# Spreading softmax reciprocals through scratch memory instead of TensorE, with V ahead of k and q later

## What was changed

- The reciprocals `rc` of each half of the tokens are written to a scratch tensor `kept` in DRAM and read back with each row repeated over its 16 partitions, into `rbs`; VectorE multiplies by `rbs`. The products `rb0` and `rb1`, and VectorE's cast and combination that made `rcs`, are gone, except for the second half of the last batch.
- The channels inside q and k are reordered (the host permutes the rows of `W_in`), so that one DMA issue spreads four heads' worth of every fourth partition: four issues for q and four for k.
- V0 moves from group 1 to group 0, ahead of k0; V1 from group 2 to group 1; q0 behind S; q1 from group 1 to group 2. The orders on ScalarE and VectorE follow; q's narrowing casts come behind the exps of group 2. wo1 stays between y0 and y1.

```diff
-PLACE = {0: ["M", "k0", "k1", "rb1"], 1: ["A", "q0", "S", "q1", "V0"], 2: ["QA", "wo0", "rb0", "V1", "PM"],
-         3: ["y0", "wo1", "y1"]}
+PLACE = {0: ["bo", "M", "V0", "k0", "k1"], 1: ["A", "V1", "S", "q0"], 2: ["QA", "q1", "wo0", "PM"], 3: ["y0", "wo1", "y1"]}
...
+        rc = sb("rc", [C, 2, 2 * CH])
+        rbs = sb("rbs", [C, 2, HALF])
+        kept = nc.dram_tensor("kept", (2 * C, 2 * CH), F32, kind="Internal").ap()
...
+            def keep_recips(at, j):
+                past(sp, rden_done, at, 2, 0, j + 1)
+                sp.dma_start(kept[C * j:C * j + C], rc[:, j]).then_inc(rc_kept[j], 16)
+
+            def load_recips(at, j):
+                past(sp, rc_kept[j], at, 16, 0, 16)
+                rows = kept[C * j:C * j + C].rearrange("(h r) q -> h (r q)", r=D)[:, 0:HALF]
+                sp.dma_start(rbs[:, j], rows[:, None, :].to_broadcast([H, D, HALF])).then_inc(rb_in[j], 16)
...
                 back = at.b() >= 0 and at.b() > 0
+                if back:
+                    keep_recips(before(at), 1)
                 if at.b() >= 0 and has_front(at):
                     wait_use(sp, misc_ready, at, "M", 1)
                     load_turned(at.b(1))
+                if back:
+                    load_recips(before(at), 1)
                 if more:
                     past(sp, mbias_ready, at, 1, 1, 1)
                     load_rows(at.b(2))
                 if back and at.b(-2) >= 0:
                     store(at)
+                if has_front(at) and at.b() >= 0:
+                    if at.b() == 0:
+                        sp.wait_ge(zeroed_act, 2)
+                    past(sp, cast_k, at, 2, 1, 2)
+                    for h in range(HR):
+                        sp.dma_start(Kz[n][h::HR, h, :], kb[h::HR, :]).then_inc(k_spread[n], 16)
+                if more and at.b() >= 0:
+                    wait_use(sp, misc_ready, at, "V1", 1)
+                    load_g(at.b(2))
+                if at.b() >= 0:
+                    keep_recips(at, 0)
+                    load_recips(at, 0)
                 if has_front(at):
-                    if at.b() >= 0:
-                        if at.b() == 0:
-                            sp.wait_ge(zeroed_pool, 1)
-                            sp.wait_ge(zeroed_act, 2)
-                        past(sp, cast_k, at, 2, 1, 2)
-                        for h in range(H):
-                            sp.dma_start(Kz[n][D * h:D * h + D, h % HR, :], kb[D * h:D * h + D, :]).then_inc(k_spread[n], 16)
-                    else:
+                    if at.b() < 0:
                         sp.wait_ge(zeroed_act, 1)
+                    if at.b() == 0:
+                        sp.wait_ge(zeroed_pool, 1)
                     evicted(sp, at, "q1")
-                    for h in range(H):
-                        sp.dma_start(Qz[n][D * h:D * h + D, h % HR, :], qs[D * h:D * h + D, :]).then_inc(q_spread[n], 16)
-                if more:
+                    for h in range(HR):
+                        sp.dma_start(Qz[n][h::HR, h, :], qs[h::HR, :]).then_inc(q_spread[n], 16)
+                if at.b() < 0:
                     wait_use(sp, misc_ready, at, "V1", 1)
-                    if at.b() < 0:
-                        sp.wait_ge(g_split, 2)
-                    load_g(at.b(2))
+                    sp.wait_ge(g_split, 2)
+                    load_g(1)
...
+                    evict_v(at, 0)
                     evict_k(at, 0)
                     evict_k(at, 1)
                     narrow_k(at, 0)
...
                 layer0(at, "A")
                 exps(at, 1, 1)
                 if more:
+                    evict_v(at, 1)
+                exps(at, 1, 2, 3)
+                layer0(at, "S")
+                if more:
                     evict_q(at, 0)
-                exps(at, 1, 2, 3)
-                if more:
-                    evict_q(at, 1)
-                layer0(at, "S")
-                if more:
-                    narrow_q(at, 0)
-                    evict_v(at, 0)
-                    narrow_q(at, 1)
                 raw(at, 0)
                 exps(at, 2, 0)
                 layer0(at, "QA")
+                if more:
+                    evict_q(at, 1)
                 exps(at, 2, 1, 2, 3)
                 if more:
-                    evict_v(at, 1)
+                    narrow_q(at, 0)
+                    narrow_q(at, 1)
                 exps(at, 3, 0, 1, 2)
...
-                nc.vector.reciprocal(rc[:], DN[:, 0:2 * CH]).then_inc(rden_done, 1)
-                past(dve, rden_done, at, 2, 0, j + 1)
-                nc.vector.tensor_copy(rch[:], rc[:]).then_inc(rc_high, 1)
-                past(dve, rc_high, at, 2, 0, j + 1)
-                nc.vector.scalar_tensor_tensor(out=rcs[:], in0=as32(rch[:]), scalar=lower, in1=rc[:], op0=ALU.mult,
+                nc.vector.reciprocal(rc[:, j], DN[:, 0:2 * CH]).then_inc(rden_done, 1)
+
+            def last_recips():
+                dve.wait_ge(rden_done, 2 * B)
+                nc.vector.tensor_copy(rch[:], rc[:, 1]).then_inc(rc_high, 1)
+                dve.wait_ge(rc_high, 1)
+                nc.vector.scalar_tensor_tensor(out=rcs[:], in0=as32(rch[:]), scalar=lower, in1=rc[:, 1], op0=ALU.mult,
                                                op1=ALU.add).then_inc(rc_split, 1)
 
-            def normalise(at, j, body_at):
-
-                src = take(dve, body_at, f"rb{j}")
+            def normalise(at, j):
+
                 past(dve, raw_out, at, 2, 0, j + 1)
-                nc.vector.tensor_tensor(On[:, j], On[:, j], src[:], ALU.mult).then_inc(out_sem(body_at, f"rb{j}"), 1)
-
-            def high_od(at, j, body_at):
-
-                evicted(dve, body_at, f"rb{j}")
+                past(dve, rb_in[j], at, 16, 0, 16)
+                nc.vector.tensor_tensor(On[:, j], On[:, j], rbs[:, j], ALU.mult).then_inc(normalised, 1)
+
+            def last_normalise():
+                src = take(dve, LAST, "rb1")
+                dve.wait_ge(raw_out, 2 * B)
+                nc.vector.tensor_tensor(On[:, 1], On[:, 1], src[:], ALU.mult).then_inc(out_sem(LAST, "rb1"), 1)
+
+            def high_od(at, j):
+
+                past(dve, normalised, at, 2, 0, j + 1)
                 nc.vector.tensor_copy(Odh[:, j], On[:, j]).then_inc(od_high, 1)
...
-                if back:
-                    normalise(before(at), 1, at)
                 if more:
                     mask_rows(at)
                 if back and at.b(-2) >= 0:
                     norm(before(at))
-                if back:
-                    high_od(before(at), 1, at)
+                if more:
+                    front(at, "V0")
                 if back and at.b(-2) >= 0:
                     scale_out(before(at))
                 maxima(at, 2)
+                if back:
+                    normalise(before(at), 1)
+                if more:
+                    front(at, "V1")
                 layer0(at, "S")
+                if back:
+                    high_od(before(at), 1)
+                recips(at, 0)
                 layer0(at, "turn")
-                if more:
-                    front(at, "V0")
-                recips(at, 0)
+                maxima(at, 3)
                 if back:
                     tail(at, 0)
-                normalise(at, 0, at)
-                maxima(at, 3)
-                if more:
-                    front(at, "V1")
                 layer0(at, "PM")
+                normalise(at, 0)
                 if not is_last(at):
-                    high_od(at, 0, at)
+                    high_od(at, 0)
+                if more:
+                    maxima(following(at), 0)
+                if back:
+                    tail(at, 1)
                 if at.b() == 0:
                     dve.wait_ge(wo_in, 16)
                     nc.vector.tensor_copy(WOh[:], WO[:]).then_inc(wo_high, 1)
                     dve.wait_ge(wo_high, 1)
                     nc.vector.tensor_tensor(WOl[:], WO[:], as32(WOh[:]), ALU.subtract).then_inc(wo_rest, 1)
-                if more:
-                    maxima(following(at), 0)
-                if back:
-                    tail(at, 1)
                 if more and has_front(following(at)):
                     high_g(following(at))
 
...
-                        if name == "rb0":
-                            broadcast(at, 0, at)
-                        elif name == "rb1":
-                            if back:
-                                broadcast(before(at), 1, at)
-                            else:
+                        if name == "bo":
+                            if not back:
                                 front(at, "bo")
                         elif name in BACK:
                             if back:
```

More of the change, by code:

```diff
@@ L30 @@
 AX_X = mybir.AxisListType.X
-PLACE = {0: ["M", "k0", "k1", "rb1"], 1: ["A", "q0", "S", "q1", "V0"], 2: ["QA", "wo0", "rb0", "V1", "PM"],
-         3: ["y0", "wo1", "y1"]}
```

(86 more changed lines are left out.)

## What the kernel has to compute

```python
# layer 0: attention between channels, both ways
def xca(q, k, v):
    attn = softmax(einsum('bhni,bhnj->bhij', q, k) * scale)
    return einsum('bhnd,bhde->bhne', v, attn)
res_p2r = xca(heads(rgb, wq_rgb), heads(geo, wk_point), heads(geo, wv_point)) @ proj_p2r.T
res_r2p = xca(heads(geo, wq_point), heads(rgb, wk_rgb), heads(rgb, wv_rgb)) @ proj_r2p.T
x = (rgb + res_p2r).T + (geo + res_r2p).T
# layer 1: q = k = v = g, chunks of 64 tokens, 8 heads of 16
scores = einsum('bnqhd,bnkhd->bnhqk', qh, kh) / sqrt(16) + where(mask > 0, 0, -1e9)
out = einsum('bnhqk,bnkhd->bnqhd', softmax(scores), vh) @ W_out.T + b_out
out = out.T * mask + x
return (out - mean(out)) * rsqrt(var(out) + 1e-5)      # over the tokens
```

## Where the time went without the edit

| | value |
|---|---|
| median of 3 runs | 478.57 us (478.27 to 478.92) |
| profiled execution | 479.6 us |
| its span on the core | 477.8 us |
| TensorE busy | 445.2 us, 93% |
| VectorE busy | 347.2 us, 73% |
| ScalarE busy | 276.7 us, 58% |
| GpSimd busy | 263.9 us, 55% |

### Profiler output for the unedited kernel

One profiled execution on the slowest core, in us unless ns is written; L12 is line 12 of the kernel. 1 busy time (PEld: TensorE's weight loads), 2 busy tenths in 40 slices (PEclk: granted clock), 3 DMA queues, 4 the chain that ended last, 5 costly groups with the idle time before them and its releaser, 6 DMA issues.

```text
span 477.8 us, 18558 instructions
## 1 busy us (share of the span) xinstructions
PE 445.2 (93%) x7836; PEld 328.9 (69%) x7836; DVE 347.2 (73%) x640; ACT 276.7 (58%) x644; POOL 263.9 (55%) x260
## 2 busy tenths in 40 slices
PE   4799999999999999999999999999999999999982
PEld 1577767767676776767777776777767677676750
DVE  6557587867778777777867777886777778677765
ACT  8574755657375474746657474665737556573530
POOL 3336455573754647465474756557385555736543
PEclk9999999999999999999999999999999999999995
DMA  5744345453554645455463544555364444534212
GB/s 206 229 128 120 110 93 178 102 175 127 135 185 80 203 101 149 152 127 189 93 199 94 154 151 102 182 106 198 100 156 158 104 178 102 170 130 90 93 45 88
DMA packets 22690, 65.48 MB, mean 137 GB/s; under 512 B 5648, under 2 KB 5904, under 8 KB 22608
## 3 DMA queue, kind: packets, MB, share of 16 engines
q1 hardware_dynamic: 22608, 64.30, 46.8%
HBM read 43.57 MB, written 8.39 MB: 109 GB/s over the span
## 4 chain that ended last, share of the span: by engine, by line
PE 65%; DVE 16%; ACT 9%; issue 7%; POOL 2%; DVEq 0%; POOLq 0%; ACTq 0%
PE sc L893 10%; PE misc L791 7%; PE misc L826 6%; PE pv L915 6%; PE misc L801 6%; PE sc L901 5%; PE misc L793 5%; PE misc L792 4%; PE dn L926 4%; DVE nmx L680 4%; DVE WYl L657 4%; PE misc L846 3%; DVE Vz L665 3%; ACT PT L517 3%; PE misc L935 2%
## 5 line engine op out<-in xcount | busy, mean ns | idle before, releaser
L379 POOL TENSOR_TENSOR mex<-nmx,i2b 128x512 bf16<-128x512 bf16 x128 | 130.6, 1041 | 156.3 <-DVE nmx L680 156.3
L517 ACT ACTIVATE PT<-sc,nb 128x256 f32<-128x256 f32 x256 | 107.6, 477 | 109.6 <-PE sc L901 109.6
L680 DVE TENSOR_REDUCE nmx<-mx 128x8 bf16<-128x512 f32 x128 | 82.0, 681 | 3.3 <-PE mx L883 3.3
L893 PE MATMUL sc<-Qz,ks 64*64 64x128 f32 x2048 | 70.7, 275 | 1.5 <-DVE nmx L680 1.5
L893 PEld LDWEIGHTS sc<-Qz,ks 64*64 64x64 f32 x2048 | 55.2, 132 | 14.1 <-issue 14.1
L591 DVE SCALAR_TENSOR_TENSOR R<-misc,bo,maskb 128x512 f32<-128x512 f32 x30 | 22.5, 751 | 30.5 <-PE misc L793 30.5
L915 PEld LDWEIGHTS pv<-PT,Vz 128*32 128x32 f32 x2048 | 31.6, 109 | 17.2 <-issue 11.4
L279 POOL TENSOR_TENSOR Gl<-G,Gh 128x512 fp32r<-128x512 f32 x30 | 37.5, 1269 | 9.8 <-DVE Gh L709 9.8
L915 PE MATMUL pv<-PT,Vz 128*32 128x64 f32 x2048 | 42.0, 222 | 0.0
L387 POOL TENSOR_TENSOR R<-R,Y 128x512 f32<-128x512 f32 x30 | 39.1, 1304 | 2.4 <-DVE R L591 2.4
L926 PE MATMUL dn<-PT,third 128*32 128x128 f32 x1024 | 39.7, 273 | 0.0
(11 more groups left out here) (109 smaller groups left out, 875.4 us busy)
## 6 DMA issues: line engine op xcount, KB each, us to landing
G<-g_in SPq DMA_DIRECT2D x16, 512.0 KB, 4.1
XT<-xT_in SPq DMA_DIRECT2D x16, 512.0 KB, 3.8
GT<-gT_in SPq DMA_DIRECT2D x16, 512.0 KB, 4.7
Qz<-qs SPq DMA_DIRECT2D x128, 64.0 KB, 2.4
X<-x_in SPq DMA_DIRECT2D x16, 512.0 KB, 4.9
maskb<-mask_in SPq DMA_DIRECT2D x16, 512.0 KB, 4.4
y_out<-R SPq DMA_DIRECT2D x15, 512.0 KB, 2.7
Kz<-kb SPq DMA_DIRECT2D x120, 32.0 KB, 2.2
```

What stands on the lines that cost most here:

```text
L379: nc.gpsimd.tensor_tensor(mex[:, n % 2, r], nmx[:, n % 2, r, :, None].to_broadcast([C, 2 * HR, CH]), i2b[:, None, :].to_broadcast([C, 2 * ...
L517: nc.scalar.activation(PT[:, n % 2, c].rearrange("p (r a) q -> p r (a q)", r=RG), SC[:, :, C * c:C * c + C], ACT.Exp, bias=nb[:, col:col + ...
L680: nc.vector.tensor_reduce(nmx[:, n % 2, r, :], MX[r][:].rearrange("p (h k) -> p h k", k=CH), AX_X, ALU.max, negate=True).then_inc(mx_taken, 1)
L893: pe.matmul(SC[o, r, C * c:C * c + C], ks[k, par, tokens(s, c)], slots(Qz[par][k, :, tokens(s, c)], e), start=(c == 0), stop=False, skip_g ...
```

## A guess before measuring

TensorE, busy 445.2 of 477.8 us (93%), was taken as the bound. Group terms 0.5 - 0.8 + 0.3 - 0.3 = -0.3 us a batch, 15 times about -4 us, gave 474.5 us, between 468 and 482 us.

## Timing with the edit

Run time went up by 5.2%.

The changed kernel takes 504.06 us (median, 500.57 to 506.76) against 478.42 us: a ratio of 1.052, 95% interval 1.047 to 1.057. It is slower by 25.6 us, and lies outside the forecast range of 468 to 482 us.

The account below looks back on a forecast made before the run.

Parts of the forecast that it names:

- it is needed late, and I expect it to land in time: The reciprocals' copy through DRAM: claimed to arrive before VectorE needs it; no separate cost was put in the sum.
- the strongest way to a slower kernel: Spread reciprocals queue behind 1 MB, VectorE holds V1's copy, q0 waits: 0.6 us more a batch, some 484 us; slower 0.21.
- runs beside the work: The copy through DRAM was claimed to proceed alongside the work, with no cost counted for it.
- Group 0: V product replaces a spreading product and its wait, k1 waits for V0's copy: 0.5 us more a batch.
- Group 1: Loses one q product (0.7 us) and a wait: 0.8 us less a batch.
- Group 2: Spreading and V products leave, q1 enters, ScalarE becomes the limit: about 4.9 us against 4.6, 0.3 us more.
- The durations that the forecast lists for ScalarE: Group 2, after the shift: exp 0.47, QA copy 0.63, q1's eviction 0.69, three exps 1.21, two casts 0.62 us each.
- the 0.5 us behind them: Group 2: dn products behind ScalarE's work, 0.5 us, counted into the about 4.9 us.
- Group 3: y0 no longer waits for WYl: about 0.3 us less a batch.
- taking two spreading products a batch off TensorE: Per batch, two products of four matmuls, 0.66 us each, and a 0.52 us bank wait leave TensorE's queue.

## Looking back

### Why the prediction was wrong

The kernel became 25.6 us slower (504.06 against 478.42 us), where about 4 us faster was forecast.

**The main cause.** The second half's reciprocals are read back from DRAM behind 1 MB of transposed inputs, and VectorE multiplies by them before it copies V1 out of its bank, which q0 needs. VectorE waits for the load, q0 waits for VectorE, TensorE stands still for 1 to 3 us in each of 14 batches, and behind most of the holes of 2 us and more its clock falls. With the multiplication alone moved behind layer 0's S, and the load left as it was, the kernel took 477.9 us: 26.5 us (25.6 over the kernel before against 0.9 under it) hang on the place of one 0.7 us instruction. With the second half's load left out in all batches but one, and the multiplication left in its place, it took 484.3 us: so waiting for the load and the clock behind it cost about 21 us, and the place of the multiplication by itself some 5 to 7 us (5.6 us by the medians, 7.4 us by 0.53 us in each of 14 batches of the traces).

**The step that failed** is the one on the copy through DRAM, "it is needed late, and I expect it to land in time". The trace of before had the two 512 KB loads landing 3.8 and 4.7 us after their issue, and the new, smaller load behind them was taken to be through soon after. In the changed kernel the span from its issue to its use was 6.1 to 8.1 us in the batches in which VectorE waited for it (the last batch, which loads no transposed inputs, left out), while VectorE came to the multiplication 4.9 to 6.0 us after it. Nor was it needed late where it stood; with the multiplication behind S, VectorE comes to it 7.0 to 9.0 us after the issue and waits in none of these batches. The prediction named this very chain (the load behind 1 MB, V1's copy held, q0 waiting) as the strongest way to a slower kernel, at 484 us; the chain was right and its price was not. It had reckoned with 0.6 us more a batch. Measured, over batches 2 to 13, were 2.2 us: 30.30 us a batch against 28.07 with the multiplication moved away. Three things make up the difference. The wait itself: in the batch with the longest one VectorE waited 2.31 us and q0 2.97 us. The clock: behind that hole of 2.97 us the granted clock was 0.60 over the next 8 us, the same matmul took 0.63 us instead of 0.40, and group 2 took 8.04 us instead of 6.74. And the multiplication itself: even with its data there, it takes 1.15 us next to GpSimd and begins where V1's copy should, which is 0.53 us of the 2.2.

**That the copy "runs beside the work"** was only half true. It needs no compute engine, but it shares the queue with everything else. With the transposed inputs issued later, behind k's spreading, the second half's load was in time and group 1 went down to 6.87 us, yet the kernel took 493.4 us, and the trace puts that on the other half: from the issue of the 64 KB write of the first half's reciprocals to that of its read, which waits for it, there passed 4.4 to 5.8 us, where it had mostly been 1.6. With the load issued ahead of the transposed inputs the kernel took 488.3 us: VectorE hardly waited for the load, but the multiplication still stood ahead of V1's copy, and two holes of 1.7 and 2.1 us opened whose cause is open. The Trainium skill says in "DMA: Bandwidth & Descriptors", section "Queues, rings and completion order", that each transfer engine takes the descriptors of one ring in order; the traces fit it, by the 5.3 us of a write behind 1.5 MB against 1.6 us of one with nothing large ahead.

**The rest of the sum** can be read from the kernel with the multiplication moved, in which the load does not disturb. Group 0 was forecast at +0.5 us and came out at +1.0 (7.96 against 6.95): k1's wait for V0's copy is 0.36 us in the best batches and up to 1.27 in others. Group 1: -0.8 forecast, -0.78 measured. Group 2: +0.3 forecast, +0.06 measured. The durations that the forecast lists for ScalarE add up to 4.24 us, with the 0.5 us behind them to 4.7, not to the 4.9 that it states. In the trace of the changed kernel the stretch from the group's first exp to the next group's scores takes 4.63 us (241.04 to 245.67), against 4.56 us before (230.53 to 235.09). Group 3: -0.3 forecast, -0.46 measured. The sum was forecast at -0.3 us a batch and came out at -0.16 (28.07 against 28.23), so even the undisturbed kernel gains only 0.9 us, a ratio of 0.998 (0.996 to 1.000). So taking two spreading products a batch off TensorE was worth almost nothing here: TensorE was busy for 427.6 us instead of 445.2, but it now waited 16.2 us in all for VectorE's copies of V, 8.5 us of them before k1 and 7.7 before q0, and 9.0 us in the middle of its output products, next to the casts, where the kernel before had neither wait.

**Rivals.** That the new order of products as such cost the time fell with the kernel that keeps that order and moves only the multiplication (477.9 us). That only the load's lateness cost it fell too: without the second half's load 4.8 us were still lost. That the load is slow in itself, wherever it stands in the queue, is true in part: it took 6.1 to 8.1 us from issue to use behind the 1 MB, 5.8 us with the 1 MB right behind it, and 4.2 us in the one such batch with the 1 MB 5 us later.

### What to carry to other kernels

Where a value comes back from DRAM, look for what stands behind its wait in the order of the engine that takes it: put everything first that frees a bank which TensorE needs, and the wait is free. Moving a transfer within one queue moves the lateness to its neighbours; list all that is issued in the 5 us ahead of it, the write half of the round trip too. Price a hole of 2 us or more in a busy TensorE above its length, for here the clock fell behind seven of ten, and take the granted clock of the stretch after the hole as the test.

### What the runs showed of the hardware that was not expected

- Some VectorE instructions stretch beside GpSimd. The multiplication (two inputs in SBUF) took 0.69 us alone and 1.15 us where it met GpSimd's pair of products for `mex`, which itself went from 2.04 to 2.48 us. The mask cast on VectorE took 0.42 us as its median in the kernel before and up to 1.46 us with the multiplication moved behind S, where it met GpSimd's subtraction for `Gl`; in that batch V0's copy came late and k1 waited for 1.27 us. The Trainium skill says in "SBUF — State Buffer", section "Who interferes with whom", that a VectorE instruction with two SBUF inputs contends with a GpSimd one that reads SBUF; the trace agrees, by the 0.69 and 1.15 us.

```profile
355.96 2.48 POOL L281 TENSOR_TENSOR Gl<-G,Gh 128x512 fp32r<-128x512 f32 x2
...
357.28 1.46 DVE L652 TENSOR_SCALAR mbias<-mrow 128x512 bf16<-128x512 f32 x1
...
360.21 0.87 DVE L686 COPY Vz<-misc 64x256 f32<-64x256 f32 x2
...
361.22 0.47 PE L819 MATMUL misc<-Gh,Wh 128*128 128x512 f32 x1 [1.27 <-DVE Vz L686]
```

- Holes of 1.0 to 1.3 us before q0 or k1 left the clock at 0.986 to 0.988 over the run; with holes of up to 3.0 us before q0 it was 0.964 in the profiled execution. In that one the clock stayed full behind three holes of 2.03 to 2.06 us and went down to 0.79, as a mean of 8 us, behind four others of 2.03 to 2.04 us: the length of the hole alone did not decide it.
- The spread read (256 KB, each of 8 rows sixteen times) took more than its size suggests: with nothing large ahead of it in the queue and nothing large right behind it, it still needed 4.2 to 5.2 us from issue to use where VectorE waited for it (3.8 us in the last batch), as long as a 512 KB load.
